# Recommendation tower on one core: folds over two units at a time, and the last two layers moved to samples on the partitions

### What does this kernel compute?

```
e = 26 table lookups by ids, 512 samples x 26 x 128, fp32
z = the 351 products of pairs among the 27 vectors (26 of e, 1 of r_dense_x) of a sample
h = concatenate([z, r_dense_x], axis=1)            # 512 x 479
h = maximum(h @ W_top1 + b_top1, 0.0)              # 512 x 512
h = maximum(h @ W_top2 + b_top2, 0.0)              # 512 x 256
y = h @ W_top3                                     # 512 x 1
```

### Which lines change?

A fold covers two units (64 samples) and runs before the pair products of the next even unit are copied, or after unit 15. In `ORDER` turns 10 and 13 stand ahead of the layer 1 steps that wait for folds, and gram 13 ahead of turn 18 and the second half of layer 1 of tile 2; the layer 3 steps are gone. For tile 3 half of layer 1's dense part stands ahead of gram 15. On ScalarE turns 18 and 19 come ahead of the copies of grams 13 and 14. Layer 2 has `h1` as the stationary and `w2` as the moving operand, so its result is samples x 256; VectorE adds the bias (for the last tile TensorE does, by a product of ones with the bias row), and one VectorE instruction takes the maximum with 0, multiplies with `w3` and sums. ScalarE no longer takes part in layers 2 and 3. `w3` and `b2` come in as 128 equal rows. `y` has the samples on the partitions and is stored by two transfers, of three tiles and of the last one; the host puts them in order.

```diff
+FOLD_UNITS = 2
...
-         ("gram", 4), ("turn", 9), ("pairs a", 0), ("turn", 10), ("gram", 5), ("pairs b", 0), ("turn", 11), ("gram", 6),
-         ("layer 2", 0), ("turn", 12), ("gram", 7), ("layer 3", 0), ("gram", 8), ("dense", 1), ("pairs a", 1), ("turn", 13),
-         ("gram", 9), ("pairs b", 1), ("turn", 14), ("gram", 10), ("layer 2", 1), ("turn", 15), ("turn", 16), ("gram", 11),
-         ("layer 3", 1), ("gram", 12), ("dense", 2), ("turn", 17), ("pairs a", 2), ("pairs b", 2), ("turn", 18),
-         ("gram", 13), ("gram", 14), ("turn", 19), ("gram", 15), ("dense", 3), ("layer 2", 2),
-         ("pairs", 3), ("layer 2", 3), ("layer 3", 2), ("layer 3", 3))
+         ("gram", 4), ("turn", 9), ("turn", 10), ("pairs a", 0), ("gram", 5), ("pairs b", 0), ("turn", 11), ("gram", 6),
+         ("layer 2", 0), ("turn", 12), ("gram", 7),  ("gram", 8), ("turn", 13), ("dense", 1), ("pairs a", 1),
+         ("gram", 9), ("pairs b", 1), ("turn", 14), ("gram", 10), ("layer 2", 1), ("turn", 15), ("turn", 16), ("gram", 11),  ("gram", 12), ("dense", 2), ("turn", 17), ("pairs a", 2), ("gram", 13), ("turn", 18), ("pairs b", 2),
+         ("gram", 14), ("turn", 19), ("bias 2", 3), ("dense a", 3), ("gram", 15), ("dense b", 3), ("layer 2", 2),
+         ("pairs", 3), ("layer 2", 3))
...
+            return ps_g[:, 0, 0, 0:H2] if t == LAST - 1 else ps_m[:, t // LAST, BANK - H2:BANK]
...
-            sp.wait_ge(y_dve, TILES - 1)
-            sp.wait_ge(y_act, 1)
-            sp.dma_start(out, y[:]).then_inc(y_stored, 16)
-            sp.wait_ge(y_stored, 16)
+            sp.wait_ge(y_dve, LAST)
+            sp.dma_start(out[0, 0:LAST * P].rearrange("(p t) -> p t", t=LAST), y[:, 0:LAST]).then_inc(y_stored, 16)
+            sp.wait_ge(y_dve, TILES)
+            sp.dma_start(out[0, LAST * P:BATCH].rearrange("(p t) -> p t", t=1), y[:, LAST:TILES]).then_inc(y_stored, 16)
+            sp.wait_ge(y_stored, 32)
...
-                pe.wait_ge(folded, (t + 1) * UNITS)
+                pe.wait_ge(folded, (t + 1) * UNITS // FOLD_UNITS)
...
-                for m in range(N2):
-                    for n in L2_ORDER:
-                        if m == 0 and n % 2:
-                            pe.wait_ge(h1_act, t * 2 + n // 2 + 1)
-                        last = pe.matmul(l2_block(t, m), w2_sb[:, n, m * P:(m + 1) * P],
-                                         h1[:, n, :], start=(n == 0), stop=(n == L2_ORDER[-1]))
-                    last.then_inc(l2_done, 1)
+                if t == LAST:
+                    pe.wait_ge(h1_act, t * 2 + 1)
+                for n in L2_ORDER:
+                    if n % 2:
+                        pe.wait_ge(h1_act, t * 2 + n // 2 + 1)
+                    last = pe.matmul(l2_block(t), h1[:, n, :], w2_sb[:, n, :],
+                                     start=(t < LAST and n == 0), stop=(n == L2_ORDER[-1]), skip_group_check=True)
+                last.then_inc(l2_done, 1)
+            def add_bias_2(t):
...
+                pe.matmul(l2_block(t), ones[:], b2_sb[0:1, :], start=True, stop=False, skip_group_check=True)
...
+                t, u = divmod(n - FOLD_UNITS + 1, UNITS)
+                samples = z[:, t % 2].rearrange("p c (q g) -> p c q g", q=QUADS)[:, :, :, u * GPU:(u + FOLD_UNITS) * GPU]
...
-            def move_y(t):
-
-                dve.wait_ge(l3_done, t + 1)
-                dve.tensor_copy(y_of(t), l3_of(t)).then_inc(y_dve, 1)
...
+            def layers_2_and_3_out(t):
+
+                if t == 0:
+                    dve.wait_ge(w23_landed, 32)
+                dve.wait_ge(l2_done, t + 1)
+                summed = l2_block(t)
+                if t < LAST:
+                    dve.tensor_tensor(h2[:], l2_block(t), b2_sb[:], ALU.add).then_inc(h2_dve, 1)
+                    dve.wait_ge(h2_dve, t + 1)
+                    summed = h2[:]
+                dve.scalar_tensor_tensor(products[:], summed, 0.0, w3_sb[:], ALU.max, ALU.mult,
+                                         accum_out=y[:, t:t + 1]).then_inc(y_dve, 1)
...
-                if n >= 1:
+                if n >= FOLD_UNITS and n % FOLD_UNITS == 0:
                     fold(n - 1)
...
-            last_turn, last_but_one = ("turn", TILES * CHUNKS - 1), ("gram", TILES * UNITS - 2)
-            swapped = {last_turn: last_but_one, last_but_one: last_turn}
+            swapped = {}
+            for turn, other in ((TILES * CHUNKS - 1, TILES * UNITS - 2), (TILES * CHUNKS - 2, TILES * UNITS - 3)):
+                swapped["turn", turn], swapped["gram", other] = ("gram", other), ("turn", turn)
...
-                elif step == "layer 2":
-                    layer_2_out(i)
-                elif step == "layer 3" and i == LAST - 1:
-                    act.wait_ge(l3_done, LAST)
-                    act.copy(y_of(i), l3_of(i)).then_inc(y_act, 1)
```

More of the change, by code:

```diff
@@ L173, in build @@
         w2_sb = sb("w2_sb", [P, N1, H2])
-        w3_sb = sb("w3_sb", [P, N2])
+        w3_sb = sb("w3_sb", [P, H2])
         b1_sb = sb("b1_sb", [P, N1])
-        b2_sb = sb("b2_sb", [P, N2])
+        b2_sb = sb("b2_sb", [P, H2])
         h1 = sb("h1", [P, N1, P])
-        h2 = sb("h2", [P, 2, N2, P])
-        y = sb("y", [1, BATCH])
+        zeros = sb("zeros", [P, 2 * P])
+        ones = sb("ones", [1, P])
+        h2 = sb("h2", [P, H2])
+        products = sb("products", [P, H2])
+        y = sb("y", [P, TILES])
         ident = sb("ident", [P, P])
@@ L215, in build @@
         ident_zeroed = sem("ident_zeroed")
-        h2_zeroed = sem("h2_zeroed")
+        zeroed = sem("zeroed")
         ident_ready = sem("ident_ready")
@@ L230, in build @@
         l2_done = sem("l2_done")
-        h2_act = sem("h2_act")
-        l3_done = sem("l3_done")
+        ones_set = sem("ones_set")
+        h2_dve = sem("h2_dve")
         y_dve = sem("y_dve")
-        y_act = sem("y_act")
         y_stored = sem("y_stored")
@@ L293, in opens_bank, with l2_block @@
         def opens_bank(t, n):
-            return t == TILES - 1 or n < 2
+            return n != 1 if t == LAST else n < 2
         def l1_finished(t, n):
             return t * N1 + (n + 1 if t == TILES - 1 else 2 + n % 2 * 2)
[L301 to L315, removed]
+        def l2_block(t):
+            return ps_g[:, 0, 0, 0:H2] if t == LAST - 1 else ps_m[:, t // LAST, BANK - H2:BANK]
         block = ctx.enter_context(nc.Block())
@@ L407, in warm_up @@
                 for _ in range(products):
-                    pe.matmul(ps_t[:, 0, 0:P], h2[:, 0, 0, :], h2[:, 0, 1, :], start=True, stop=True)
+                    pe.matmul(ps_t[:, 0, 0:P], zeros[:, 0:P], zeros[:, P:2 * P], start=True, stop=True)
             def spread_ids(i):
@@ L433, in look_up @@
                 last.then_inc(looked_up, 1)
-            def layer_3(t):
-                for m in range(N2):
[L438 to L441, removed]
             def transpose_chunk(k):
@@ L493, in gram, with layer_1_dense @@
                 last.then_inc(gram_done, 1)
-            def layer_1_dense(t):
+            def layer_1_dense(t, blocks):
                 if t == 0:
@@ L501, in layer_1_dense @@
                 else:
-                    pe.wait_ge(h2_act, min(t, LAST - 1) * N2)
                     pe.wait_ge(y_dve, min(t, LAST - 1))
-                for n in range(N1):
+                    pe.wait_ge(h1_dve, t * 2)
+                    pe.wait_ge(h1_act, t * 2)
+                for n in blocks:
                     pe.matmul(l1_block(t, n), w1d_sb[:, n * P:(n + 1) * P], dense_sb[:, t * P:(t + 1) * P],
@@ L530, in layer_2 @@
                 pe.wait_ge(h1_dve, (t + 1) * 2)
-                for m in range(N2):
-                    for n in L2_ORDER:
-                        if m == 0 and n % 2:
-                            pe.wait_ge(h1_act, t * 2 + n // 2 + 1)
-                        last = pe.matmul(l2_block(t, m), w2_sb[:, n, m * P:(m + 1) * P],
-                                         h1[:, n, :], start=(n == 0), stop=(n == L2_ORDER[-1]))
-                    last.then_inc(l2_done, 1)
-            pe.wait_ge(h2_zeroed, 1)
+                if t == LAST:
[7 more added lines that the diff above has]
+            def add_bias_2(t):
+                pe.wait_ge(ones_set, 1)
+                pe.wait_ge(biases_landed, 32)
+                pe.wait_ge(h1_act, t * 2)
+                pe.matmul(l2_block(t), ones[:], b2_sb[0:1, :], start=True, stop=False, skip_group_check=True)
+            pe.wait_ge(zeroed, 1)
             warm_up(WARM_UP[0])
@@ L559, in _ @@
                 elif step == "dense":
-                    layer_1_dense(i)
+                    layer_1_dense(i, range(N1))
+                elif step == "dense a":
+                    layer_1_dense(i, range(2))
+                elif step == "dense b":
+                    layer_1_dense(i, range(2, N1))
                 elif step == "pairs":
@@ L569, in _ @@
                 else:
-                    layer_3(i)
+                    add_bias_2(i)
         @block.vector
@@ L591, in fold @@
                 dve.wait_ge(z_dve, n + 1)
```

(36 more changed lines are left out.)

### Where does the old version spend its time?

The page is one execution under the profiler, slowest core; times in us unless marked ns, Lnnn a source line. Parts: engine busy times, 40 slices in busy tenths (PEclk is TensorE's granted clock), DMA queues, the critical chain, the costliest instruction groups (busy, mean ns, idle before and its releaser), DMA issues.

```text
span 110.9 us, 2498 instructions
## 1 busy us (share of the span) xinstructions
PE 102.9 (93%) x706; PEld 90.1 (81%) x706; DVE 82.4 (74%) x224; ACT 89.7 (81%) x212; POOL 71.1 (64%) x77
## 2 busy tenths in 40 slices
PE   5959999999999999998897999989999899969892
PEld 5937777786877658798897999889999799969791
DVE  6399969998999993378999768694864963799211
ACT  5399999999999999479989999782997874799232
POOL 2778777777777777777777677777777677100000
DMA  2994464737283639871121112111121112100000
GB/s 44 270 250 133 152 169 118 222 82 209 68 234 54 212 84 250 326 228 54 54 66 48 54 48 67 53 51 54 55 69 51 48 47 71 30 0 0 0 0 1
DMA packets 6131, 11.17 MB, mean 101 GB/s; under 512 B 2308, under 2 KB 3589, under 8 KB 6118
## 3 DMA queue, kind: packets, MB, share of 16 engines
q1 hardware_dynamic: 3830, 6.35, 19.4%
q0 software_dynamic: 2272, 4.66, 15.6%
q10 hardware_dynamic: 16, 0.02, 0.0%
HBM read 11.01 MB, written 0.00 MB: 99 GB/s over the span
## 4 chain that ended last, share of the span: by engine, by line
PE 41%; ACT 32%; DVE 19%; issue 6%; ACTq 0%; DVEq 0%
PE ps_g L491 13%; DVE z L284 11%; ACT distance L694 11%; PE ps_m L512 9%; ACT onehot L699 8%; ACT hi L679 6%; ACT z L284 6%; PE ps_m L535 5%; PE ps_t L468 4%; PE ps_m L431 3%; PE ps_t L408 3%; DVE onehot L625 3%; DVE z L597 2%; PE ps_m L505 2%; PE ps_t L512 1%
## 5 line engine op out<-in xcount | busy, mean ns | idle before, releaser
L397 POOL DMA_INDIRECT rows<-streamed_table_dram,row_numbers x47 | 45.7, 972 | 14.3 <-issue 14.3
L284 DVE COPY z<-ps_g 32x56 f32<-32x56 f32 x128 | 33.2, 260 | 12.0 <-PE ps_g L491 10.3
L284 ACT COPY z<-ps_g 32x56 f32<-32x56 f32 x128 | 33.4, 261 | 7.3 <-PE ps_g L491 5.6
L491 PE MATMUL ps_g<-xt 128*128 128x112 f32 x256 | 31.4, 277 | 1.8 <-ACT xt L260 0.8
L491 PEld LDWEIGHTS ps_g<-xt 128*128 128x128 f32 x256 | 29.7, 192 | 3.1 <-issue 2.3
L625 DVE TENSOR_TENSOR onehot<-ps_g,codes_sb 125x1024 fp32r<-125x1024 f32 (+1 forms) x16 | 23.0, 1477 | 1.9 <-PE ps_g L413 1.9
L431 PE MATMUL ps_m<-onehot,hi 125*128 125x512 f32 x64 | 18.7, 419 | 1.3 <-ACT hi L679 1.1
L379 POOL DMA_INDIRECT rows<-streamed_table_dram,row_numbers x16 | 16.4, 1028 | 4.9 <-issue 4.9
L431 PEld LDWEIGHTS ps_m<-onehot,hi 125*128 125x128 f32 x64 | 10.9, 188 | 7.0 <-ACT hi L679 2.0
L694 ACT ACTIVATE distance<-ps_g,codes_sb 125x512 f32<-125x512 f32 x24 | 14.8, 697 | 2.1 <-PE ps_g L413 1.7
L431 PE MATMUL ps_m<-onehot,lo 125*128 125x512 f32 x64 | 15.9, 390 | 0.0
(11 more groups left out here) (48 smaller groups left out, 80.2 us busy)
## 6 DMA issues: line engine op xcount, KB each, us to landing
table<-tbl_dram SPq DMA_DIRECT2D x8, 448.0 KB
rows<-streamed_table_dram SPq DMA_DIRECT2D x128, 0.5 KB
rows<-streamed_table_dram,row_numbers POOLq DMA_INDIRECT x63, 2.5
w1p_sb<-w_pairs_dram SPq DMA_DIRECT2D x1, 768.0 KB, 6.5
w_sb<-w_dram SPq DMA_DIRECT2D x1, 512.0 KB
table<-tbl_dram SPq DMA_DIRECT2D x8, 52.0 KB
rows<-r_dense_x_dram SPq DMA_DIRECT2D x1, 256.0 KB, 5.6
w1d_sb<-w_dense_dram SPq DMA_DIRECT2D x1, 256.0 KB, 2.8
```

The source lines that it names most:

```text
L284: last = copy(dst, src)
L397: pool.indirect_dma_start(out=rows[:, t, FIRST_STREAMED + at, :], out_offset=None, in_=streamed_table, in_offset=bass.IndirectOffsetOnAxis ...
L491: last = pe.matmul(ps_g[:, n % 2, g // GPB, at:at + GROUP * COLS], vectors[:, b * ROWS:b * ROWS + P], xt[:, b:b + GROUP, 0:COLS], start=Tr ...
```

### How long did it take before?

| | us |
|---|---|
| median of 3 | 114.33 (113.19 to 114.54) |
| the profiled execution: its time | 113.0 |
| its span | 110.9 |
| PE busy | 102.9 (93%) |
| ACT busy | 89.7 (81%) |
| DVE busy | 82.4 (74%) |
| POOL busy | 71.1 (64%) |
| copies of the pair products to `z`, DVE | 33.2 |
| copies of the pair products to `z`, ACT | 33.4 |

### Did it help?

Run time went up by 4.6%.

The changed kernel took 119.08 us (median of 5; 118.09 to 121.25) against 114.33: ratio 1.0462, 95% interval 1.0404 to 1.052. It is slower by 4.6%. The profiled execution of the changed kernel took 118.09 us with a span of 116.3; before these were 113.0 and 110.9.

What follows compares the result with a forecast made beforehand. Bounds: TensorE, nearly always busy until about 98 us, with GpSimd's gathers close behind; then one chain behind gram 15. Sum 0.65 + 0.14 + 0.87 - 0.3 = 1.36 us less, 1.3 kept: 113.0 us, range 111.5 to 114.1.

Steps and rivals of the forecast that it cites:

- the store's price: At the end: the last store writes 128 pieces of 4 bytes instead of one row, costing 0.3 us, which no row prices.
- The strongest way to the other side: Scattered store (2.5 us) and VectorE's added work ahead of layer 1's last results cost more than the gain; ends at 115.2 us.
- the late start of pairs: Before the last pairs: VectorE's added work in front of layer 1's last results delays them; no separate size given.
- the chance of 0.05 for slower: Whole kernel: slower by over 2%, chance 0.05; within 2% 0.73, faster by over 2% 0.22.
- The end of the chain: Last tile: layer 2 from 1.84 to 1.7 us; then one VectorE pass of 0.5 us replaces 1.37, 0.87 less.
- Up to the last pairs: Up to the start of the last pairs: 0.65 us less, from no fold before gram 15's copies and an earlier gram 15.
- the gathers: Until about 98 us: GpSimd's serial gathers run close behind TensorE, so only some 0.4 us saved in the middle reaches the end.
- the prediction's sum: Gains without the store's price: 1.66 us; with its 0.3 us taken off, 1.36.

### Why was the prediction wrong?

**The main cause.** The kernel became 4.6% slower because the final store writes 128 pieces of 4 bytes side by side, and such a store takes 7.5 us to land. With that store alone made one piece of 512 bytes (the last tile's results left out), the changed kernel took 111.76 us against 113.21 before (ratio 0.9855, 0.9808 to 0.9902); with such a scattered store in place of its own, and nothing else changed, the kernel before took 119.56 us against 113.36 (one execution each). Everything waits for the last landing: 6.4 us more behind the last issue, less the 1.0 us by which that issue came sooner, is the 5.4 us that the span grew.

**The step that failed: the store's price.** The prediction put 0.3 us on the change from one row to 128 pieces of 4 bytes, and said that no row priced it. The end after the last issue went from 1.5 us to 7.9: the term was 6.4 us, over twenty times what was put down. The strongest way to the other side named this very store, but with a cost of 2.5 us (114.33 - 1.66 + 2.5 gives its 115.2; the late start of pairs that it also names has no price in that), so the range (111.5 to 114.1) and the chance of 0.05 for slower were both built on a number that nothing held. An unpriced term behind the last instruction needs a wide range, since there is no slack to absorb it.

**What the price consists of.** It isn't the number of pieces or of packets, for 128 pieces of 16 bytes landed in 2.2 us and 128 pieces of 12 bytes in 2.3. It isn't the size of 4 bytes, for 128 such pieces landed in 1.4 us when they lay 512 bytes apart and in 1.9 us when they lay 16 bytes apart. Only 4-byte pieces side by side took 7.5 us. (The landings of 1.4, 1.9 and 2.2 us are of one execution each; 7.5 us was found in both kernels.) In the changed kernel a last store of 128 pieces shows the same 144 packets in each of these shapes, done about 1.1 us after the issue, whether it lands early or late; the delay is in the completion of the writes. The trace has the 16 steps in which a store's semaphore rises: for the 4-byte pieces side by side they came one after another from 3.5 to 7.5 us after the issue, for those 512 bytes apart all between 1.25 and 1.41 us. The Trainium skill, DMA: Bandwidth & Descriptors, "Specifications", says that transfers under 512 bytes are done by read-modify-write (the bytes around are read, and written back with the new ones). The runs show that being under that size is not enough for a long landing: all these pieces are far below it, and they land in anything from 1.4 to 7.5 us by their size and how close they lie. That several read-modify-writes of the same stretch of memory are done one after another would explain this, and the spread of the steps fits it; that part is argued, as no profile shows the memory's side. What size such a stretch has was not measured.

**The end of the chain: right for the last pass, too much for layer 2.** The prediction gave 0.87 us for replacing ScalarE's pass, layer 3 and the copy of `y` by one VectorE pass, and 0.14 us for layer 2. Measured: from the end of layer 2's products to `y` 0.47 us (107.87 to 108.34) against 1.37 before, so 0.90 us; layer 2's step in the chain 1.78 us against 1.84, so 0.06 us, less than half of what was put on it. The pass itself took 0.42 us and 0.08 more for reading the sum, near the estimate of 0.5.

**Up to the last pairs: wrong, 0.65 us expected, none found.** The prediction put 0.65 us on an earlier end of the last pair products and copies. Layer 1's products with the last tile's pairs began at 103.16 us, before at 103.19. The traces show three places where the gain went. First, the gathers: TensorE stood idle for 0.56 us ahead of the last turn but one (turn 18), with its gathered rows as the releaser. The last gather was issued at 94.00 us, before at 93.72; with the median landing of 2.5 us that is 96.5, and the last turn (turn 19) began at 96.47, before at 96.59. The prediction said that the gathers (the row lookups that GpSimd issues) hold the middle, but it took their times over unchanged: of the 0.4 us that it saw there, 0.12 was left. With the last store's pieces 16 bytes apart, one execution had those rows later still: the last turn waited 1.02 us for them, and the last store was issued at 109.43 instead of 108.37. Second, gram 15's operand was copied by 97.78, but TensorE still had the bias product and half of the dense products ahead of gram 15, which began at 98.23 (98.05 before). Third, without the fold in front VectorE's copies of gram 15's results did start at once, but then side by side with ScalarE's: eight copies took 2.23 us instead of 2.07, and both ended at 102.43 against 102.60 for VectorE before; the double fold took 0.57 us where the single one took 0.43. What each of these places is worth was not tried by a run of its own.

**What the rest of the change is worth.** In the two profiles `y` is ready 1.0 us sooner (108.34 against 109.35). With the store as one piece the medians differ by 1.45 us. Without the price of the store the prediction's sum is 1.66 us. The forecast of a small gain was right for all but the store, and the store decided. That 1.45 is near 1.66 doesn't bear out the terms: 0.65 of the 1.66 was not found in the trace, and the last store's issue moved by a microsecond between executions of the changed kernel that differ only in their stores.

**The lower mean clock is an effect.** The changed kernel's clock was 0.977 on average, but 1.00 in every stretch with work; it fell to 0.50 (1.2 of 2.4 GHz) at about 111 us, when TensorE had been idle since 107.9 and the kernel only waited for its store. The kernel before with the scattered store shows the same: 0.985 on average, 1.00 from 108 to 112 us and 0.70 from there to the end at 117.8.

### What carries over to other kernels?

When a result moves from one row to one value per partition, the store turns into pieces of 4 bytes, and where these lie side by side in memory the landing can cost more than the computation saved: here 7.9 us from the issue to the end against 1.5. Give each partition 16 bytes by holding the results of several tiles back for one store (it landed in 2.2 us; the changed kernel with it, whole output included, took 112.77 us in one execution, against 113.21 before), or space the pieces out and let the host gather them. Price the last store from a trace, above all when it is the last thing in the program: a term there has no slack, and one run of the old kernel with only its store changed (119.56 us against 113.36) would have shown the sign of the result.

### What did the runs show of the hardware?

- The landing of 128 pieces from 128 partitions, by size and distance: 4 bytes side by side 7.5 us (in two kernels alike), 12 bytes side by side 2.3 and 2.4, 12 bytes at every 16 bytes 2.3, 16 bytes side by side 2.2, 4 bytes at every 16 bytes 1.9, 4 bytes at every 512 bytes 1.4. The shorter landings are of one or two executions each, so their order among themselves is not secured; the 7.5 stands far outside them.
- The DMA share doesn't show such a wait: in the changed kernel the packets of the slow store filled 8% of one microsecond, and the 6 us that followed had a DMA share of 0.00. The wait shows in the time from issue to landing (7.5 us) and in SP's wait (7.1 us).
- fp32 products with 256 moving columns took 1.78 us for eight records of the chain, 0.22 us each, against 1.84 us for sixteen with 128 columns, 0.115 us each: half as many instructions of twice the width gained only 3%.
